# The gated residual is summed in PSUM: transposed output projection, gate on ScalarE, transposes added onto x on TensorE

## The diff under test

The projection is computed transposed (channels on the partitions, 512 tokens at a time) at part 5 instead of 6.5. ScalarE evicts it and multiplies each partition by its gate at the same time. At part 6.5 TensorE writes x into a bank by a float32 matmul with the identity and adds the transposed tiles onto it; ScalarE copies the sum to x1. The two multiplies and two additions of VectorE go, and so does the broadcast load of the gate rows. The gate of a chunk's sequence becomes a column of `mod_cols`, made at the start.

```diff
-FINISH = ([(3.5, f"yT1{b}") for b in range(CH_B)] + [(6.5, f"out{b}") for b in range(CH_B)]
+FINISH = ([(3.5, f"yT1{b}") for b in range(CH_B)] + [(5, f"out{b}") for b in range(CH_B)]
+          + [(6.5, f"xs{b}") for b in range(CH_B)]
...
-        gated_out = e_dt[:, :].rearrange("p (t d) -> p t d", d=D)
+        gated_T = e_dt
...
-                    sp.dma_start(mod_bc[:, :, :], mod_rows_d[bass.ds(f * CH_B, CH_B), 0:D].partition_broadcast(P)
-                                 ).then_inc(s_modbc, 16)
...
@@ ScalarE
             def finish_part(f, k, banks):
+                if k == 5:
+                    act.wait_ge(s_dt, 2 * (f + 1))
+                    for b in range(CH_B):
+                        src, at = take(banks, f"out{b}"), bass.ds(f * CH_B + b, 1)
+                        act.activation(gated_T[:, b * SEQ:(b + 1) * SEQ], src, ACT.Copy, scale=mod_cols[:, 4, at]
+                                       ).then_inc(s_ga, 1)
+                if k == 7:
+                    for b in range(CH_B):
+                        src = take(banks, f"xs{b}").rearrange("p (q d) -> p q d", d=D)
+                        act.copy(x1[:, b * (SEQ // P):(b + 1) * (SEQ // P), :], src).then_inc(s_x1, 1)
@@ VectorE
-                if k == 7:
-                    dve.wait_ge(s_xr, 16 * (f + 1))
-                    dve.wait_ge(s_modbc, 16 * (f + 1))
-                    for b in range(CH_B):
-                        tiles = slice(b * SEQ // P, (b + 1) * SEQ // P)
-                        name = f"out{b}"
-                        dve.wait_ge(s_full[banks.bank(name)], banks.full(name))
-                        dve.tensor_tensor(gated_out[:, tiles, :], side[:, banks.bank(name), :].rearrange(
-                            "p (q d) -> p q d", d=D), mod_bc[:, b:b + 1, :].to_broadcast([P, SEQ // P, D]), ALU.mult
-                            ).then_inc(s_ga, 1)
-                        dve.wait_ge(s_ga, 2 * f + b + 1)
-                        dve.tensor_tensor(x1[:, tiles, :], x1[:, tiles, :], gated_out[:, tiles, :], ALU.add
-                                          ).then_inc(s_x1, 1)
@@ TensorE
+                if k == 5:
+                    pe.wait_ge(s_yg, 4 * (f + 1))
+                    for b in range(CH_B):
+                        dst = claim(banks, f"out{b}", i, i + 1, f)
+                        for half in range(HALVES):
+                            last = pe.matmul(dst, w_out[:, half, :], yg[:, parity(f), half, b * SEQ:(b + 1) * SEQ],
+                                             start=half == 0, stop=half == HALVES - 1)
+                        done(last, f"out{b}")
                 if k == 6.5:
-                    pe.wait_ge(s_yg, 4 * (f + 1))
-                    for b in range(CH_B):
-                        dst = claim(banks, f"out{b}", i, i + 1, f)
+                    pe.wait_ge(s_xr, 16 * (f + 1))
+                    for b in range(CH_B):
+                        dst = claim(banks, f"xs{b}", i, i + 1, f)
+                        pe.wait_ge(s_ga, 2 * f + b + 1)
+                        pe.matmul(dst, ident_f[:, :], x1[:, b * tiles:(b + 1) * tiles, :].rearrange("p q d -> p (q d)"),
+                                  start=True, stop=False)
                         for q in range(tiles):
                             t0 = (b * tiles + q) * P
-                            for half in range(HALVES):
-                                last = pe.matmul(dst[:, q * D:(q + 1) * D], yg[:, parity(f), half, t0:t0 + P], w_out[:, half, :],
-                                                 start=half == 0, stop=half == HALVES - 1)
-                        done(last, f"out{b}")
+                            last = pe.matmul(dst[:, q * D:(q + 1) * D], gated_T[:, t0:t0 + P], ident_f[:, :],
+                                             start=False, stop=q == tiles - 1, is_transpose=True)
+                        done(last, f"xs{b}")
```

More of the change, by code:

```diff
@@ L125, in dram @@
         return nc.dram_tensor(name, shape, dt, kind="Internal").ap()
-    mod_rows_d = dram("mod_rows_d", [BATCH, 2 * D], F32)
+    mod_rows_d = dram("mod_rows_d", [BATCH, D], F32)
     c_rows_d = dram("c_rows_d", [STATES, CT], BF16)
@@ L169, in adaln_block @@
         c_silu = sb("c_silu", [P, BATCH], F32)
-        mod_cols = sb("mod_cols", [P, 4, BATCH], F32)
+        mod_cols = sb("mod_cols", [P, 5, BATCH], F32)
         x_sb = sb("x_sb", [P, TT, D], F32)
@@ L195, in adaln_block @@
         h = sb("h", [P, H_RING, 2, CT], F32)
-        mod_bc = sb("mod_bc", [P, CH_B, D], F32)
+        col_abs = sb("col_abs", [P, BATCH], F32)
+        col_sign = sb("col_sign", [P, BATCH], F32)
         y_sb = sb("y_sb", [P, CH_B, SEQ], BF16)
@@ L223, in adaln_block @@
         slot_t = logits
-        gated_out = e_dt[:, :].rearrange("p (t d) -> p t d", d=D)
+        gated_T = e_dt
         wmod_sb = e_dt[:, 0:6 * D]
[L226 to L229, removed]
+        mod_rows = l_dt[0:BATCH, 0:D]
+        gate_abs = x1[0:BATCH, 0, :]
+        gate_sign = x1[0:BATCH, 2, :]
+        mod_out = x1[0:BATCH, 4, :]
         ends_cmp = e_dt[:, 0:SORTED * EXPERTS].rearrange("p (q e) -> p q e", e=EXPERTS)
@@ L299, in adaln_block @@
         s_yg = sem("s_yg")
-        s_xr, s_modbc = sem("s_xr"), sem("s_modbc")
+        s_xr = sem("s_xr")
         s_ga = sem("s_ga")
@@ L374, in reader @@
                 return done, 4 * j + 2 * n[0] + n[1] + 1
-            if kind in ("out", "hT", "hR", "logit"):
-                return {"out": s_ga, "hT": s_h2T, "hR": s_h2, "logit": s_logit}[kind], 2 * f + n[0] + 1
+            if kind in ("out", "xs", "hT", "hR", "logit"):
+                return {"out": s_ga, "xs": s_x1, "hT": s_h2T, "hR": s_h2, "logit": s_logit}[kind], 2 * f + n[0] + 1
             return {"xT": s_hT, "proj": s_proj, "bT": s_bT}[kind], 2 * j + n[0] + 1
@@ L396, in _ @@
             sp.dma_start(w_router[:, :], w_routerT).then_inc(s_w, 16)
-            sp.wait_ge(s_modrow, 1)
-            sp.dma_start(mod_rows_d.rearrange("b (k d) -> b k d", d=D), mod_out).then_inc(s_modout, 16)
+            sp.wait_ge(s_modrow, 2)
+            sp.dma_start(mod_rows_d, mod_out).then_inc(s_modout, 16)
             def store_c_rows(j):
@@ L446, in turn @@
                         sp.dma_start(h2[:, b * TT // CH_B:(b + 1) * TT // CH_B, HEAD + D:ROW],
-                                     mod_rows_d[bass.ds(f * CH_B + b, 1), D:2 * D].partition_broadcast(P).to_broadcast(
+                                     mod_rows_d[bass.ds(f * CH_B + b, 1), :].partition_broadcast(P).to_broadcast(
                                          [P, TT // CH_B, D])).then_inc(s_gaterow, 16)
@@ L563, in vector_done @@
                     pool.wait_ge(s_low, 2 * i + 2)
-                if k == 6 and finish:
-                    pool.wait_ge(s_x1, 2 * i)
                 if k == 10:
@@ L645, in _ @@
                                bias=ones_f[:, 0:1]).then_inc(s_modsb, 1)
-            act.copy(mod_rows, drive[0:BATCH, 1, 0:2 * D].rearrange("p (k d) -> p k d", d=D)).then_inc(s_modsb, 1)
-            act.wait_ge(s_modsb, 5)
-            act.wait_ge(s_modrow, 1)
+            act.copy(mod_cols[:, 4, :], drive[:, 0, 4 * BATCH:5 * BATCH]).then_inc(s_modsb, 1)
+            act.copy(mod_rows, drive[0:BATCH, 1, 0:D]).then_inc(s_modsb, 1)
+            act.wait_ge(s_modsb, 6)
+            act.wait_ge(s_modrow, 2)
             act.wait_ge(s_aneg, 1)
@@ L873, in _ @@
             dve.tensor_scalar(a_neg[:, :, :], a_neg[:, :, :], -1.0, None, ALU.mult).then_inc(s_aneg, 1)
[L875 to L883, removed]
+            dve.wait_ge(s_modsb, 6)
+            gates = ((mod_rows, gate_abs, gate_sign, mod_out),
+                     (mod_cols[:, 4, :], col_abs[:, :], col_sign[:, :], mod_cols[:, 4, :]))
+            for raw, size, sign, _ in gates:
+                dve.scalar_tensor_tensor(size, raw, -1.0, raw, ALU.mult, ALU.max).then_inc(s_rows, 1)
+                dve.tensor_scalar(sign, raw, 0.0, 2.0, ALU.is_ge, ALU.mult).then_inc(s_rows, 1)
+            dve.wait_ge(s_rows, 4)
+            for _, size, _, _ in gates:
+                dve.tensor_scalar(size, size, 0.25, None, ALU.max).then_inc(s_rows, 1)
+            dve.wait_ge(s_rows, 6)
+            for _, size, sign, gate_ in gates:
+                dve.scalar_tensor_tensor(gate_, sign, -1.0, size, ALU.add, ALU.mult).then_inc(s_modrow, 1)
             def moments(n, src, st, m, s_st, s_done):
@@ L1186, in _ @@
             pe.wait_ge(s_const, N_CONST)
-            for n, part in enumerate((0, 1, 3, 4)):
+            for n, part in enumerate((0, 1, 3, 4, 2)):
                 pe.matmul(drive[:, 0, n * BATCH:(n + 1) * BATCH], wmod_sb[:, part * D:(part + 1) * D], c_silu[:, :],
                           start=True, stop=True)
[L1190 to L1193, removed]
+            pe.matmul(drive[0:BATCH, 1, 0:D], c_silu[:, :], wmod_sb[:, 5 * D:6 * D], start=True, stop=True
+                      ).then_inc(s_mod, 1)
             pe.wait_ge(s_convd, HALVES * (TAPS + 1))
-            pe.wait_ge(s_modsb, 5)
```

(17 more changed lines are left out.)

## What the kernel has to compute

```python
mod = (_silu(L0_c) @ L0_wmod).reshape(L0_c.shape[0], 6, 1, -1)
sa, ca, ga, sb, cb, gb = (mod[:, 0], mod[:, 1], mod[:, 2], mod[:, 3], mod[:, 4], mod[:, 5])
ga = (2 * (ga >= 0) - 1) * jnp.maximum(jnp.abs(ga), 0.25)
gb = (2 * (gb >= 0) - 1) * jnp.maximum(jnp.abs(gb), 0.25)
h = _layernorm(x, axis=-1) * (1 + ca) + sa
x = x + ga * _L0_attn_ref(h, ...)
h = _layernorm(x, axis=-1) * (1 + cb) + sb
x = x + gb * _L0_ffn_ref(h, ...)
```

## The kernel as it stood

| | before |
|---|---|
| median time | 1069.81 us |
| the profiled execution | 1070.26 us, span 1068.5 us |
| VectorE busy (DVE) | 955.8 us, 89% |
| TensorE matmul busy (PE) | 734.4 us, 69% |
| GpSimd busy (POOL) | 676.7 us, 63% |
| ScalarE busy (ACT) | 614.2 us, 57% |
| TensorE's granted clock, mean | 0.837 of full |
| chunk stages, 430 to 530 us: DVE, PE, ACT, POOL | 98.1, 69.6, 69.5, 72.5 us of 100 |

### Profiler output for the unedited kernel

The page is one execution under the profiler, slowest core; times in us unless marked ns, Lnnn a source line. Parts: engine busy times, 40 slices in busy tenths (PEclk is TensorE's granted clock), DMA queues, the critical chain, the costliest instruction groups (busy, mean ns, idle before and its releaser), DMA issues.

```text
span 1068.5 us, 25214 instructions
## 1 busy us (share of the span) xinstructions
PE 734.4 (69%) x9124; PEld 639.7 (60%) x9124; DVE 955.8 (89%) x1525; ACT 614.2 (57%) x813; POOL 676.7 (63%) x289
## 2 busy tenths in 40 slices
PE   3457577676867677667667776777666732799995
PEld 1246466465746556555556566656565621799995
DVE  2499999999999999999999999999999964588885
ACT  4778587757776677657676757576643210233431
POOL 1067676666886687668666866786678343266665
PEclk9779879988888898989786977888887865799998
DMA  2400220042124112411240143114201626454542
GB/s 66 160 17 6 100 85 21 22 139 65 51 64 147 45 50 77 151 55 40 86 154 28 47 118 114 36 47 138 85 23 50 206 75 203 112 137 130 136 134 65
DMA packets 79614, 93.17 MB, mean 87 GB/s; under 512 B 8144, under 2 KB 64800, under 8 KB 79520
## 3 DMA queue, kind: packets, MB, share of 16 engines
q1 hardware_dynamic: 73120, 74.44, 23.6%
q0 software_dynamic: 6400, 17.34, 4.5%
HBM read 66.79 MB, written 20.77 MB: 82 GB/s over the span
## 4 chain that ended last, share of the span: by engine, by line
DVE 59%; issue 14%; PE 14%; DMA 3%; SPq 3%; ACT 3%; DVEq 2%; POOL 2%; POOLq 0%; ACTq 0%
DVE h L1073 42%; PE y L1362 3%; PE drive L1423 3%; PE y L1436 3%; DVE stat L886 2%; DVE late_w L897 2%; DVE e_dt L910 1%; DVE h L990 1%; POOL sorted_d L547 1%; DMA h<-mod_rows_d 1%; DMA decay<-sorted_d 1%; DVE du_parts L932 1%; DVE dt L915 1%; SPq L475 1%; DVE e_dt L973 1%
## 5 line engine op out<-in xcount | busy, mean ns | idle before, releaser
L599 POOL TENSOR_TENSOR h<-h,c_rep 128x2048 f32<-128x2048 f32 x125 | 510.2, 4082 | 278.5 <-DVE h L1073 80.3
L1073 DVE TENSOR_TENSOR_SCAN h<-decay,drive 128x512 f32<-128x512 f32 x512 | 580.3, 1197 | 10.4 <-PE drive L1343 8.1
L660 ACT ACTIVATE decay<-dt,a_neg 128x1024 f32<-128x1024 bf16 x256 | 278.9, 1144 | 82.5 <-DVE h L1073 82.1
L1362 PE MATMUL y<-ident_f,h 128*128 128x128 f32 x2048 | 320.1, 323 | 0.8 <-DVE h L1079 0.5
L1362 PEld LDWEIGHTS y<-ident_f,h 128*128 128x128 f32 x2048 | 295.9, 171 | 12.3 <-issue 5.2
L1343 PE MATMUL drive<-late_w,duT 64*128 64x64 bf16 x4096 | 109.8, 201 | 211.3 <-DVE h L1073 204.8
L1343 PEld LDWEIGHTS drive<-late_w,duT 64*128 64x128 bf16 x4096 | 81.9, 101 | 254.3 <-DVE h L1073 217.1
L621 POOL DMA_INDIRECT out<-h2T,ids x72 | 90.1, 1251 | 66.1 <-DVE h2T L1173 49.3
L547 POOL DMA_INDIRECT sorted_d<-h,slot_i x64 | 66.7, 1042 | 39.8 <-DMA h<-mod_rows_d 17.1
L847 ACT ACTIVATE u<-drive 128x512 f32<-128x512 f32 x72 | 43.0, 597 | 84.5 <-PE drive L1423 84.5
L1423 PE MATMUL drive<-decay,c_rep 128*128 128x128 f32 x576 | 69.1, 279 | 0.7 <-ACT decay L838 0.7
(11 more groups left out here) (149 smaller groups left out, 825.6 us busy)
## 6 DMA issues: line engine op xcount, KB each, us to landing
c_rep<-c_rows_d SPq DMA_DIRECT2D x64, 512.0 KB, 6.2
decay<-sorted_d SPq DMA_DIRECT2D x72, 128.0 KB
decay<-sorted_d SPq DMA_DIRECT2D x72, 64.5 KB
x_sb<-x_in SPq DMA_DIRECT2D x9, 512.0 KB, 4.0
x<-x_in SPq DMA_DIRECT2D x8, 512.0 KB, 6.1
h<-x SPq DMA_DIRECT2D x8, 512.0 KB, 3.9
h<-mod_rows_d SPq DMA_DIRECT2D x16, 256.0 KB, 11.8
late_w<-w_fc_in SPq DMA_DIRECT2D x8, 256.0 KB, 5.6
```

The lines of the kernel that those rows point to most:

```text
L599: pool.tensor_tensor(hk, hk, c_rep[:, pair, :, :], ALU.mult).then_inc(s_hc, 1)
L660: last = act.activation(decay[:, DECAY_SLOT[k], s, :], dt[:, half, :], ACT.Exp, scale=a_neg[:, half, 2 * pair + s:2 * pair + s + 1])
L1073: last = dve.tensor_tensor_scan(h[:, k % H_RING, s, t0], decay[:, DECAY_SLOT[k], s, t0], pairs[:, :, s], 0.0, ALU.mult, ALU.add)
L1362: last = pe.matmul(y[:, b, q * P:(q + 1) * P], h[:, k % H_RING, s, t0:t0 + P], ident_f[:, :], start=first and q == 0, stop=final and q == ...
```

## On the chip

Faster: a run takes 0.56% less time than it did.

The changed kernel takes 1063.97 us (median of 8 runs, 1061.64 to 1068.6) against 1069.95 us before (8 runs, 1069.3 to 1071.81): ratio 0.9944, 95% interval 0.993 to 0.9958, or 6.0 us less. The profiled execution took 1064.88 us.

A forecast was written before the change was run, and what follows sets the result against it. VectorE was taken as the limit, but its 19.3 us gain as mostly lost waiting for TensorE's step-7 drives: net -0.7 to +0.5 us per chunk, seven times, giving 1068.5 us, between 1060 and 1078 us.

The forecast's parts named there:

- VectorE is the limit between the first and the last chunk: Between first and last chunk VectorE is busy about 98% of the time; four operations of about 0.69 us per chunk go.
- The eighth chunk has nothing to win: In the eighth chunk the removed work gains nothing, because VectorE then waits 4.6 us for the scatter.
- TensorE's new work in step 6 takes 2.9 us: Step 6 on TensorE: eight float32 transposes, 0.96 us, and two float32 matmuls of 512 columns, 1.9 us.
- the step-7 scan starts about where it did: Step-7 drives end near 492.5 us, scan starts about 492.68; 0.3 to 1 us earlier where the clock is full.
- The sum: End of the step-7 drives on TensorE: 490.35 - 1.06 + 2.9 + 0.3 = 492.5 us.
- ScalarE's evictions cost 0 to 1 us ahead of step 8 in some chunks: Four more evictions, some 2.8 us, precede the convolution's activations, whose banks gate step 8's drives; 0 to 1 us lost.
- Per chunk -0.7 to +0.5 us: Net change in time per chunk, counted seven times.
- The opposite case, 1078 us: TensorE's extra 3 us per chunk and ScalarE's evictions delay steps 7 and 8, 1.2 us per chunk beyond the old start.
- the full 19 us: VectorE work removed in the seven chunks that overlap a scan: 2.76 us each, 19.3 us in all.

## Review

### Why the prediction was right, and where its steps missed

**The main cause.** The change takes four operations, 2.75 us per chunk, off VectorE between the scans of steps 6 and 7, and 1.3 us of that return as a wait for TensorE: the new float32 matmuls and transposes (2.7 us) stand ahead of the drives that the step-7 scan needs. From the step-6 scan to the step-7 scan it takes 5.9 us instead of 7.1 to 7.5 us. That is 1.2 to 1.75 us in each of the seven turns that finish a chunk, 10 us in all; smaller losses leave 6.0 us of it. With the two identity matmuls (the float32 ones that write x into the bank) issued twice, this wait grew from 1.3 to 3.1 us and the kernel took 1072.02 us, 0.7 us more than the kernel before, timed beside it.

**GpSimd had to come along.** Before, GpSimd held its step-6 multiply 2.02 us until VectorE had added x1, and its chain from the step-5 to the step-9 multiply took 29.8 us (485.62 to 515.39). The change drops that wait: the chain takes 27.8 us. In both kernels VectorE is held behind step 10 until this chain is over (0.27 us of hold in turn 5 before, 0.47 us after), so steps 6 to 11 got shorter, 33.45 to 32.1 us in that turn, only because the chain did. This follows from the traces; no run relieved VectorE and kept GpSimd's wait, so what the drop alone is worth isn't measured.

**In most turns the wait for TensorE costs nothing beside GpSimd.** With the identity matmuls left out that wait was gone and the kernel took 1059.95 us, 5.4 us less against the kernel before; with TensorE's work left as before the change and a plain copy out of PSUM by ScalarE in place of VectorE's work it took 1063.72 us, 1.6 us less. Yet in both, and in the changed kernel, steps 6 to 11 of turns 3 to 7 take 32.1 us. That is set by GpSimd: five multiplies of 4.09 us, six scatter issues of 1.0 us and 1.4 us of gaps between them, and VectorE's next operation with two SBUF inputs is held until they end. Of the 5.4 us only 0.4 lie in such a stretch (turn 2, which scatters nothing); 2.2 are waits under a lower clock that this run's trace lacks, and the rest lies ahead of turn 2 and behind the last scan. With half a multiply taken out of GpSimd as well, the stretch fell to 31.2 us and the time to 1053.05 us; with one more GpSimd operation of 0.93 us in the changed kernel the stretch rose to 33.0 us.

The Trainium skill, SBUF — State Buffer, section "Who interferes with whom", states that a VectorE instruction with two SBUF inputs contends with a GpSimd instruction that reads SBUF. The trace agrees: `shift`, an operation on 8 columns with two SBUF inputs, takes 0.61 us in the changed kernel, 1.08 us without the identity matmuls and 1.49 us with the added GpSimd operation, each time ends 0.03 us after the multiply, and takes 0.14 us where the multiply was over before it began. The scans, with one input in PSUM, run beside the multiplies at 1.2 us each in all kernels.

**The forecast, point by point.**

- *1068.5 us, between 1060 and 1078; faster by over 0.2% the likeliest of three outcomes, at 0.42.* It came out at 1063.97 us, inside, and faster by 0.56%. The centre was 4.5 us too high. That it was no further off is in part luck: 10 us were won where the forecast saw next to nothing, and 4 of them were lost at places that it doesn't have.
- *VectorE is the limit between the first and the last chunk, and 2.76 us per chunk come off it.* Right on the work: 955.8 us became 936.7. Not quite on the limit: some of VectorE's busy time behind step 10 is a wait for GpSimd, 0.27 us per turn in turns 3 to 7 before the change and 2.4 us in turn 8, where a 0.14 us `shift` took 2.50 us.
- *The eighth chunk has nothing to win, since VectorE waits for the scatter there.* Right. x1 came about 3 us later after the last scan, the wait for the scatter fell from 4.6 to 1.4 us, and the stretch from the last scan to the end went from 219.1 to 219.9 us.
- *TensorE's new work in step 6 takes 2.9 us.* Nearly right: 2.7 us.
- *So the step-7 scan starts about where it did, and 0.3 to 1 us earlier where the clock is full.* This is the step that failed: it started 1.2 us earlier in the turns whose clock was full before, and 1.55 to 1.75 us earlier in the others. The sum was built on a turn in which TensorE's clock fell: the y sums took 3.19 us and the transposes of du 1.49 us. In the same place the changed kernel's trace shows 1.92 and 1.06 us. The mechanism was right, and its base was 1.7 us too long. The granted clock of this stretch shows it, before and then after (window, length, busy us of PE, PEld, DVE, ACT, POOL, clock, DMA share, GB/s):

```profile
485.20:492.70 7.50, 7.38 (x87) 6.17 (x86) 7.19 (x10) 6.76 (x7) 5.49 (x3) 0.77 0.15 55
```

```profile
482.00:488.00 6.00, 5.87 (x80) 4.61 (x76) 4.66 (x6) 5.39 (x8) 5.80 (x3) 1.00 0.09 33
```

  Before, the clock was at 2.4 GHz for part of the stretch and at 1.2 for the rest, in four of the seven turns; these took 7.45 to 7.5 us from step 6 to step 7 and the other three 7.1. In the changed kernel it was at 2.4 GHz throughout in every turn. Which of the two levels a stretch gets moved with the schedule. It wasn't tried whether the change itself did this.
- *ScalarE's evictions cost 0 to 1 us ahead of step 8 in some chunks.* Not in the changed kernel, whose step-8 scan didn't wait (its four new evictions took 2.4 us, not 2.8). The chain is real, though: once the step-7 wait was taken away, 0.9 us appeared there.
- *Per chunk -0.7 to +0.5 us.* The seven turns got 0.3 to 1.5 us shorter, so the better end was set too near.
- *The opposite case, 1078 us.* Its mechanism, TensorE and ScalarE both late ahead of step 7, is what the run with the projection in step 6 showed: 1082.01 us. In the changed kernel the projection stands in step 5, where TensorE had the time.

What the prediction left out altogether is GpSimd, both the wait that the change takes off it and the hold that it puts on VectorE. The hold grew by 0.2 us per turn here. Had TensorE's work been free, GpSimd would have kept back 1.3 to 1.7 us of the 2.75 per chunk in turns 3 to 7, and a forecast of the full 19 us would have failed on it.

**What was given back.** Of the 10 us won ahead of step 7, the profiled execution returned 1 us behind step 10, where VectorE now waits longer for GpSimd, 2.1 us in three turns in which the step-14 scan waits for its drives, 0.6 us in the last turn at step 9, 0.4 us ahead of the first scan and 0.8 us behind the last one. The waits at step 14 stand where the clock was at its lower level, 1.2 GHz, through the whole stretch from step 13 to step 14 (granted 0.50; before, 0.66 and no wait in the same turns). They weren't there in the trace of the kernel with one more GpSimd operation, so the new TensorE work alone doesn't bring them. The clock thus gave some 1.6 us at step 7 and took 2.1 us at step 14. The executions of the changed kernel lie up to 7 us apart (1061.64 to 1068.6).

### What to carry to other kernels

When work is taken off the busiest engine, look at the instruction that engine meets next, and at what the engine that feeds it has queued ahead: work moved there is paid back at once. The same four matmuls of 1 us, with the two evictions behind them, cost nothing to be seen in step 5 and 2 to 4.5 us per turn in step 6. Then ask what the stretch would take if that were free, by adding up every other engine between two fixed points, its own waits for the work that goes included; here GpSimd's 28 us chain set a floor 1.0 to 1.4 us below the old time of the stretch, and 2.75 us of work removed couldn't give more than that. And look up the granted clock of the turn that a sum is built on: the one used here was 0.4 us longer than its neighbours with a full clock, and TensorE's work in it 1.7 us longer than in the changed kernel.

### What the runs showed of the hardware

- A VectorE operation with two SBUF inputs that a GpSimd multiply holds up shows neither idle time nor a releaser in the profile: it is recorded as a long busy one. The first `shift`, on 8 columns, took 0.61, 1.08 or 1.49 us in place of 0.14, and only the timeline of both engines shows why. The Trainium skill, SBUF — State Buffer, section "🔬 SBUF: two separate sides", calls the shared pair of ports "an **exclusive lock**, not a bandwidth split"; in these traces the held operation ends 0.03 us after the multiply does.
- A float32 matmul of 512 columns with the identity is two instructions and takes 0.86 us at the full clock (484.83 to 485.69), a transpose of 128 columns in float32 about 0.11 us ((486.13 - 485.69) / 4). The same 512 columns cost twice as much added by a matmul as by four transposes.
- The step-7 wait in the changed kernel was 1.2 to 1.35 us in all seven turns, at a granted clock of 1.00 throughout. In the run with the projection in step 6 it was 3.3 us in a turn at 1.00, 4.0 us at 0.80 to 0.82 and 5.8 to 5.9 us at 0.67 (mean from the step-6 to the step-7 scan).
